# Attention outputs produced already transposed, with 64 columns of ones beside the values

## The edit

The values become the weights, with 64 columns of ones beside them (`val` is laid out value, ones, value, so that even heads have ones behind and odd heads ones ahead), and the probabilities are streamed as 512 (self) or 256 (cross) columns. The product comes out with the head's 64 dimensions on one half of the partitions and the sum, repeated 64 times, on the other. The steps `a_ot` and `b_ot` are gone. `a_div` and `b_div` take reciprocals of 64 partitions by 256 elements and multiply. The rests `a_otlo`, `b_otlo` and the normalisation `a_norm` are made by GpSimd in place of VectorE; the normalised tokens go straight into `xr` and `x1` is gone. The fetches of the last stage have a set of buffers for each of the six batches, and its results buffers of their own. The load of the constants `same` and `columns` is issued by SyncE in place of ScalarE. The orders of all engines and the banks are drawn up anew; the list of TensorE ends with `7.c_expert:7`, and `7.idle` steps are no more.

```diff
-        val = sb("val", [P, NT, HKV, VW])
+        val = sb("val", [P, NT * HKV // 2, 3, DH])
...
+        def with_ones(t, n, rows):
+            return t[0:rows, n // 2, n % 2:n % 2 + 2, :].rearrange("p a d -> p (a d)")
+
+        def with_sums(n):
+            return (slice(0, DH), slice(DH, P)) if n % 2 == 0 else (slice(DH, P), slice(0, DH))
...
             def a_pv(b, g, p):
...
-                for it in range(NT):
-                    for h in range(2):
-                        c = (it * 2 + h) * VW
-                        for jt in range(NT):
-                            ins_ = mm(o[:, c:c + VW], prob[p][:, jt, h * N + it * P:h * N + (it + 1) * P],
-                                      val[:, jt, g, :], start=(jt == 0), stop=(jt == NT - 1))
+                for jt in range(NT):
+                    ins_ = mm(o[:, :], with_ones(val, jt * HKV + g, P), prob[p][:, jt, :], start=(jt == 0), stop=(jt == NT - 1))
...
-            def a_ot(b, g):
-                pe.wait_ge(done["a_div"], nth("a_div", b, g, 1))
-                o = take(("a_ot", b, g))
-                for p in range(2):
-                    ins_ = turn(o, lambda it: att[:, it, 2 * p:2 * p + 2, :], p)
-                ins_.then_inc(done["a_ot"], 1)
...
             def b_pv(b, p):
...
+                for h in range(2):
+                    for jt in range(NT + 1):
+                        m = P if jt < NT else NC_
+                        ins_ = mm(o[:, h * N:(h + 1) * N], with_ones(valx, jt * HX + 2 * p + h, m),
+                                  probx[0:m, jt, h * N:(h + 1) * N], start=(jt == 0), stop=(jt == NT))
...
-            def over_sum(dst, o, rd):
-                o4 = o[:, 0:2 * NT * VW].rearrange("p (t h d) -> p t h d", t=NT, h=2)
-                link(v.reciprocal(rd[:], o4[:, :, :, DH]))
-                return v.tensor_tensor(dst, o4[:, :, :, 0:DH], rd[:].unsqueeze(3).to_broadcast([P, NT, 2, DH]), ALU.mult)
-
             def a_div(b, g, p):
                 if p == 0 and (b, g) != (0, 0):
-                    dve.wait_ge(done["a_ot"], nth("a_ot", b, g - 1) if g else nth("a_ot", b - 1, HKV - 1))
+                    dve.wait_ge(done["a_otlo"], nth("a_otlo", b, g - 1) if g else nth("a_otlo", b - 1, HKV - 1))
                 o = filled("a_pv", b, g, p)
-                over_sum(att[:, :, 2 * p:2 * p + 2, :], o, rden[p]).then_inc(done["a_div"], 1)
+                rows, sums = with_sums(g)
+                dst = [att_t[h * DH:(h + 1) * DH, p, :] for h in range(2)]
+                for h in range(2):
+                    ins_ = v.reciprocal(dst[h], half(o, h)[sums])
+                link(ins_)
+                for h in range(2):
+                    ins_ = v.tensor_tensor(dst[h], half(o, h)[rows], dst[h], ALU.mult)
+                ins_.then_inc(done["a_div"], 1)
...
+            def a_otlo(b, g):
+                pool.wait_ge(done["a_othi"], nth("a_othi", b, g))
+                tt(att_lo[:], att_t, att_hi[:], ALU.subtract).then_inc(done["a_otlo"], 1)
+
+            def b_otlo(b):
+                pool.wait_ge(done["b_othi"], nth("b_othi", b))
+                tt(attx_lo[:], attx_t, attx_hi[:], ALU.subtract).then_inc(done["b_otlo"], 1)
...
-        yg = [t[:].rearrange("p j n -> p (j n)") for t in prob]
-        kept = [x_t, x_n]
+        yg = [t[:].rearrange("p h n -> p (h n)").bitcast(F32) for t in (*t1, *t2)]
+        yg += [t[:].rearrange("p j n -> p (j n)") for t in prob]
+        kept = [t[1][:, 2 * i:2 * i + 2, :].bitcast(F32) for t in (k1, k2) for i in range(2)] + [x_t[:], x_n[:]]
+        result = [t[:].rearrange("p t h d -> p t (h d)") for t in (att, rot_s[0])]
```

More of the change, by code:

```diff
@@ L29 @@
 MASKED = 3e38
-VW = DH + 1
 NS = 6
@@ new lines @@
+        1.a_scores:1:0:1/E 1.a_scores:1:1:0/C 1.a_scores:1:1:1/B 1.a_mrow:2/D 1.a_pv:1:0/E 1.a_turn:3/C 1.a_pv:1:1/B
+        0.b_max:0/A 1.a_scores:2:0:0/D 1.a_scores:2:0:1/G 1.a_scores:2:1:0/E 1.a_scores:2:1:1/F 1.a_pv:2:0/D
+        1.a_max:3:0/G 2.a_turn:K/E 1.a_max:3:1/B 1.a_max:3:2/F 1.a_max:3:3/C 0.b_max:1/A 0.b_max:2/G 1.a_wo:1
+        1.a_mrow:3/B 1.a_pv:2:1/F 0.b_max:3/C 1.a_scores:3:0:0/B 1.a_scores:3:0:1/D 1.a_scores:3:1:0/A
+        1.a_scores:3:1:1/G 1.a_pv:3:0/B 1.a_pv:3:1/F 1.a_wo:2 2.a_proj:V/D 2.a_proj:0/C 2.a_proj:1/A 0.b_mrow/G
@@ new lines @@
+        1.a_wo:3 2.a_turn:0/E 2.a_proj:2/B 2.a_turn:1/F 0.b_scores:0:0/D 0.b_scores:0:1/C 0.b_scores:0:2/G
+        2.a_max:0:0/A 2.a_max:0:1/B 2.a_proj:3/D 0.b_pv:0/C 2.a_max:0:2/G 0.b_scores:1:0/E 0.b_scores:1:1/A
+        0.b_scores:1:2/B 2.a_max:0:3/D 2.a_max:1:0/F 2.a_max:1:1/G 2.a_max:1:2/E 0.b_pv:1/A 2.a_mrow:0/B 2.a_max:1:3/C
+        1.b_ct/D 3.a_proj:K/F 2.a_scores:0:0:0/B 2.a_scores:0:0:1/G 1.b_cproj/A 2.a_mrow:1/D 0.b_wo/E
+        2.a_scores:0:1:0/B 2.a_scores:0:1:1/C 1.b_zt/G 2.a_turn:2/D 2.a_pv:0:0/E 2.a_pv:0:1/B 1.b_cturn/C 1.b_proj:q/A
@@ new lines @@
+        2.a_max:2:0/G 1.b_proj:k/F 2.a_scores:1:0:0/E 2.a_scores:1:0:1/B 2.a_scores:1:1:0/D 2.a_scores:1:1:1/E
+        2.a_pv:1:0/C 2.a_turn:3/B 2.a_pv:1:1/G 1.b_proj:v/D 2.a_max:2:1/E 3.a_turn:K/A 2.a_max:2:2/C 2.a_max:2:3/G
+        2.a_max:3:0/D 2.a_wo:0 2.a_max:3:1/B 2.a_max:3:2/E 2.a_max:3:3/C 2.a_mrow:2/G 0.c_x2t/D 1.b_turn:q/G 2.a_wo:1
+        2.a_scores:2:0:0/B 2.a_scores:2:0:1/A 2.a_scores:2:1:0/D 2.a_scores:2:1:1/E 0.c_gate/C 1.b_maxc:0/F
+        2.a_mrow:3/B 1.b_turn:k/A 2.a_pv:2:0/D 2.a_pv:2:1/G 0.c_count/E 1.b_maxc:1/B 2.a_scores:3:0:0/C
@@ new lines @@
+        2.a_scores:3:0:1/F 2.a_scores:3:1:0/D 2.a_scores:3:1:1/C 2.a_pv:3:0/F 2.a_pv:3:1/G 2.a_wo:2 1.b_max:0/D
+        3.a_proj:V/C 1.b_max:1/B 1.b_max:2/A 1.b_max:3/F 3.a_proj:0/D 3.a_proj:1/C 3.a_proj:2/G 1.b_mrow/B
+        3.a_proj:3/A 3.a_turn:0/F 3.a_turn:1/D 2.a_wo:3 1.b_scores:0:0/C 1.b_scores:0:1/B 1.b_scores:0:2/E
+        3.a_max:0:0/G 3.a_max:0:1/A 3.a_max:0:2/C 3.a_max:0:3/B 1.b_pv:0/E 3.a_max:1:0/F 1.b_scores:1:0/G
+        1.b_scores:1:1/A 1.b_scores:1:2/C 3.a_max:1:1/B 3.a_mrow:0/G 3.a_max:1:2/D 3.a_max:1:3/A 1.b_pv:1/C
@@ new lines @@
+        3.a_scores:0:0:0/G 3.a_scores:0:0:1/E 3.a_scores:0:1:0/F 3.a_scores:0:1:1/G 4.a_proj:K/E 3.a_turn:2/F 2.b_ct/C
+        3.a_pv:0:0/G 1.b_wo/B 3.a_mrow:1/D 3.a_pv:0:1/A 2.b_zt/E 3.a_max:2:0/C 2.b_cproj/D 3.a_scores:1:0:0/G
+        3.a_max:2:1/F 3.a_max:2:2/A 3.a_max:2:3/E 3.a_scores:1:0:1/B 3.a_scores:1:1:0/C 3.a_scores:1:1:1/G
+        2.b_proj:q/B 3.a_turn:3/C 3.a_pv:1:0/G 4.a_turn:K/F 3.a_mrow:2/A 3.a_pv:1:1/E 2.b_proj:k/D 2.b_cturn/G
+        1.c_x2t/C 3.a_wo:0 2.b_proj:v/A 3.a_max:3:0/E 3.a_max:3:1/F 2.b_turn:q/B 1.c_gate/C 3.a_scores:2:0:0/A
@@ new lines @@
+        3.a_wo:1 3.a_scores:2:0:1/E 3.a_max:3:2/F 3.a_max:3:3/G 3.a_scores:2:1:0/C 3.a_scores:2:1:1/A 3.a_pv:2:0/E
+        3.a_mrow:3/B 3.a_pv:2:1/C 2.b_maxc:0/A 2.b_maxc:1/F 1.c_count/G 3.a_scores:3:0:0/B 3.a_scores:3:0:1/E
+        3.a_scores:3:1:0/D 3.a_scores:3:1:1/B 3.a_pv:3:0/A 3.a_pv:3:1/E 2.b_turn:k/D 4.a_proj:V/B 3.a_wo:2
+        4.a_proj:0/C 4.a_proj:1/G 4.a_proj:2/F 2.b_max:0/A 2.b_max:1/B 2.b_max:2/E 2.b_max:3/D 4.a_turn:0/C
+        4.a_proj:3/G 3.a_wo:3 4.a_max:0:0/A 2.b_mrow/B 4.a_turn:1/F 4.a_max:0:1/E 4.a_max:0:2/D 4.a_max:0:3/B
@@ new lines @@
+        5.a_proj:K/C 2.b_scores:0:0/A 2.b_scores:0:1/E 2.b_scores:0:2/D 4.a_max:1:0/A 4.a_max:1:1/G 4.a_max:1:2/E
+        4.a_mrow:0/B 2.b_pv:0/D 4.a_scores:0:0:0/B 4.a_scores:0:0:1/F 4.a_scores:0:1:0/A 4.a_scores:0:1:1/G
+        2.b_scores:1:0/B 2.b_scores:1:1/F 2.b_scores:1:2/D 4.a_max:1:3/A 4.a_pv:0:0/E 4.a_mrow:1/G 4.a_turn:2/B
+        2.b_pv:1/F 3.b_ct/D 4.a_pv:0:1/A 4.a_max:2:0/G 4.a_scores:1:0:0/E 4.a_scores:1:0:1/C 3.b_cproj/D
+        4.a_scores:1:1:0/F 4.a_scores:1:1:1/B 2.b_wo/E 4.a_turn:3/C 4.a_max:2:1/A 4.a_pv:1:0/F 3.b_zt/G 4.a_max:2:2/B
@@ new lines @@
+        4.a_wo:0 5.a_turn:K/E 4.a_max:2:3/A 4.a_max:3:0/D 4.a_max:3:1/G 4.a_pv:1:1/F 4.a_mrow:2/B 3.b_proj:q/A
+        2.c_x2t/B 3.b_proj:k/C 4.a_scores:2:0:0/F 4.a_scores:2:0:1/D 4.a_scores:2:1:0/G 4.a_scores:2:1:1/F
+        4.a_pv:2:0/D 4.a_pv:2:1/G 4.a_max:3:2/E 3.b_cturn/F 4.a_wo:1 4.a_max:3:3/B 3.b_proj:v/D 4.a_mrow:3/G
+        2.c_gate/E 3.b_turn:q/B 4.a_wo:2 3.b_turn:k/A 4.a_scores:3:0:0/D 4.a_scores:3:0:1/F 4.a_scores:3:1:0/G
+        4.a_scores:3:1:1/E 2.c_count/C 3.b_maxc:0/D 4.a_pv:3:0/F 3.b_maxc:1/B 4.a_pv:3:1/G 5.a_proj:V/E 5.a_proj:0/D
@@ new lines @@
+        5.a_scores:1:0:0/F 5.a_scores:1:0:1/G 3.b_pv:1/C 5.a_max:2:1/B 5.a_scores:1:1:0/D 5.a_scores:1:1:1/F
+        5.a_max:2:2/A 5.a_max:2:3/G 5.a_turn:3/E 5.a_pv:1:0/D 4.b_ct/C 3.b_wo/F 5.a_pv:1:1/B 4.b_zt/A 4.b_cproj/G
+        5.a_max:3:0/D 5.a_max:3:1/C 6.a_turn:K/F 5.a_wo:0 4.b_proj:q/E 4.b_proj:k/A 5.a_max:3:2/B 3.c_x2t/D
+        5.a_mrow:2/C 4.b_proj:v/G 4.b_cturn/F 5.a_max:3:3/C 5.a_wo:1 3.c_gate/G 5.a_scores:2:0:0/D 5.a_mrow:3/B
+        5.a_scores:2:0:1/C 5.a_scores:2:1:0/E 4.b_turn:q/G 5.a_scores:2:1:1/D 5.a_pv:2:0/B 5.a_pv:2:1/C 3.c_count/F
@@ new lines @@
+        5.a_scores:3:0:0/E 5.a_scores:3:0:1/D 5.a_scores:3:1:0/B 5.a_scores:3:1:1/E 5.a_pv:3:0/D 4.b_turn:k/C
```

(145 more changed lines are left out.)

443 lines of the change are left out of this document (164 added, 279 removed).

## The computation

```python
# self-attention: q, k get a rotary embedding first
dots = jnp.einsum('bhid,bhjd->bhij', q, k) * SCALE
attn = jax.nn.softmax(dots, axis=-1)
out = jnp.einsum('bhij,bhjd->bhid', attn, v)
out = out.transpose(0, 2, 1, 3).reshape(b, n, HEADS * DIM_HEAD)
return out @ Wo + bo
...
# cross-attention: q, k normalised; keys are 77 context rows and the 256 tokens
attn = jax.nn.softmax(attn, axis=-1)
out = jnp.einsum('bhij,bhjd->bhid', attn, v)
out = out.transpose(0, 2, 1, 3).reshape(b, m, INNER)
return out @ Wo.T + bo
...
x = _layernorm(x + _L0_attn_ref(...))
x = _layernorm(x + _L0_xattn_ref(ctx_768, x, ...))
x = _layernorm(x + _L0_ffn_ref(x, ...))
```

## The kernel as it stood

| | before |
|---|---|
| time, median of 3 runs | 637.83 us (637.21 to 638.17) |
| time of the profiled execution | 636.33 us |
| its span | 634.5 us |
| TensorE matmul busy | 613.2 us (97%), 4804 instructions |
| VectorE busy | 490.0 us (77%), 1202 |
| ScalarE busy | 374.5 us (59%), 734 |
| GpSimd busy | 233.6 us (37%), 233 |
| chain that ended last | PE 84%, DVE 9%, POOL 3%, issue 2% |

### One profiled run, no edit

How to read it: one execution, slowest core, us unless ns; L and a number is a source line. 1 busy time by engine, 2 the same in 40 slices (tenths; PEclk the granted TensorE clock), 3 DMA queues, 4 the chain that set the end, 5 groups by cost and what they waited for, 6 DMA issues and landing times.

```text
span 634.5 us, 13558 instructions
## 1 busy us (share of the span) xinstructions
PE 613.2 (97%) x4804; PEld 573.7 (90%) x4804; DVE 490.0 (77%) x1202; ACT 374.5 (59%) x734; POOL 233.6 (37%) x233
## 2 busy tenths in 40 slices
PE   6799899999999999999999999999999999999998
PEld 4689889999999989999999999989999989889895
DVE  4895799397978787977888888889699983674573
ACT  3896477357745675558645784567367654673332
POOL 6963540045234332424162334250423400314661
DMA  7340000001000001001010100100001234443342
GB/s 265 105 137 1 17 20 1 3 18 39 2 35 18 23 18 35 18 2 39 2 51 2 26 23 26 40 17 1 36 6 35 92 97 130 150 139 103 109 137 97
DMA packets 30593, 33.55 MB, mean 53 GB/s; under 512 B 5208, under 2 KB 26880, under 8 KB 30528
## 3 DMA queue, kind: packets, MB, share of 16 engines
q1 hardware_dynamic: 26880, 25.41, 12.7%
q0 software_dynamic: 2304, 6.29, 3.0%
q10 hardware_dynamic: 1344, 0.99, 0.5%
HBM read 20.46 MB, written 12.06 MB: 51 GB/s over the span
## 4 chain that ended last, share of the span: by engine, by line
PE 84%; DVE 9%; POOL 3%; issue 2%; DMA 1%; ACT 1%; DVEq 0%; ACTq 0%; POOLq 0%; SPq 0%
PE bank_C L788 3%; PE bank_F L788 3%; PE bank_G L788 2%; PE bank_Y L811 2%; PE bank_Y L812 2%; PE bank_Y L813 2%; PE bank_A L788 2%; PE bank_E L788 2%; DVE mx L1467 2%; PE bank_D L919 2%; PE bank_B L788 2%; PE bank_G L919 2%; PE bank_D L788 2%; PE bank_G L703 1%; DVE t L1458 1%
## 5 line engine op out<-in xcount | busy, mean ns | idle before, releaser
L1290 POOL TENSOR_TENSOR rot_c<-rot_c,rot_s 128x512 f32<-128x512 f32 x40 | 51.7, 1296 | 93.2 <-DVE rot_s L1450 92.6
L1340 POOL TENSOR_TENSOR ri<-ss,half_neg 128x8 f32<-128x8 f32 x16 | 26.2, 1646 | 31.6 <-DVE ss L1531 31.1
L811 PE MATMUL bank_Y<-w_hi,att_hi 128*128 128x256 f32 x128 | 37.4, 292 | 0.0
L812 PE MATMUL bank_Y<-w_lo,att_hi 128*128 128x256 f32 x128 | 36.2, 283 | 0.0
L813 PE MATMUL bank_Y<-w_hi,att_lo 128*128 128x256 f32 x128 | 36.1, 282 | 0.0
L1360 POOL DMA_INDIRECT prob<-ys,row_at x24 | 23.1, 962 | 27.2 <-DMA ys<-rot_s 17.6
L1357 POOL DMA_INDIRECT xs<-arena,row_at x12 | 11.9, 993 | 44.9 <-DVE row_at L1686 42.1
L788 PE MATMUL bank_C<-val,prob 128*128 128x65 f32 x208 | 25.0, 273 | 0.0
L788 PEld LDWEIGHTS bank_C<-val,prob 128*128 128x128 f32 x208 | 24.3, 192 | 0.3 <-ACT prob L1126 0.3
L811 PEld LDWEIGHTS bank_Y<-w_hi,att_hi 128*128 128x128 f32 x128 | 24.2, 189 | 0.1
L812 PEld LDWEIGHTS bank_Y<-w_lo,att_hi 128*128 128x128 f32 x128 | 24.2, 189 | 0.1
(11 more groups left out here) (869 smaller groups left out, 2466.5 us busy)
## 6 DMA issues: line engine op xcount, KB each, us to landing
k<-xs SPq DMA_DIRECT2D x32, 128.0 KB, 2.0
ys<-rot_s SPq DMA_DIRECT2D x16, 256.0 KB, 2.2
x_n<-x_dram SPq DMA_DIRECT2D x8, 256.0 KB, 2.7
arena<-ex_dram SPq DMA_DIRECT2D x4, 512.0 KB, 3.9
x_t<-x_t_dram SPq DMA_DIRECT2D x7, 256.0 KB, 2.7
arena<-q_dram SPq DMA_DIRECT2D x2, 512.0 KB, 7.1
arena<-o_dram SPq DMA_DIRECT2D x2, 512.0 KB, 8.0
xs<-same SPq DMA_DIRECT2D x8, 128.0 KB
```

What stands on the lines that cost most here:

```text
L811: mm(o, l_hi, r_hi, start=(g == 0 and it == 0 and p == 0), stop=False, skip_group_check=True)
L812: mm(o, l_hi, r_lo, start=False, stop=False, skip_group_check=True)
L1290: tt(rot[n % 2], rot[n % 2], rot_s[n % 2][:].rearrange("p t h d -> p (t h) d"), ALU.add).then_inc(done["a_rot"], 1)
L1340: tt(ri[n][:], ss[n][:], half_neg[:], ALU.pow).then_inc(done["b_ri"], 1)
```

## Timing with the edit

Change in run time: +36.2%.

The changed kernel takes 866.24 us (864.62 to 867.74, 4 runs) against 637.52 us before (635.62 to 638.17): ratio 1.3616, 95% interval 1.3585 to 1.3648. The profiled execution's span is 862.6 us, against 634.5 before.

The account below looks back on a forecast made before the run. The prediction took TensorE to set the pace in the steady part, with VectorE close behind after the change. From 637.8 us it took 12 us for TensorE's lighter work and 10 us at the end: 616 us, range 600 to 638.

Parts of the forecast that it names:

- I price all four at 0.41: VectorE, each of 80 divisions: two reciprocals and two multiplications over 256 elements a partition, each priced at 0.41 us.
- term of +84 us for the 80 divisions: VectorE: work added by replacing narrow reciprocals and multiplications with two wide ones of each per division, +84 us.
- The rival: VectorE: 256-element reciprocals run at several cycles an element, 1.2 us each; some 670 us of work, kernel near 700; slower 0.20.
- TensorE loses about 22 us: TensorE: 40 turns of attention outputs go (17.6 us) and streaming saves 5 us, together about 22 us.
- The price of a product: TensorE, self-attention product: four matmuls of 512 columns at about 0.43 us, 1.72 us against 1.78 before.
- the saving of 5 us by streaming: TensorE: 0.06 us saved in each of 64 products, about as little in 16 cross-attention products, 5 us together.
- Waits will take back nearly half: I keep 12: Steady part: VectorE close behind TensorE, so waits take back nearly half of TensorE's 22 us; 12 us gained.
- 10 us at the end: End of kernel: six buffers let GpSimd's gathers run early and matmuls that only filled waits go, 10 us gained.
- about 50: VectorE's net added work: +84 us for divisions, -27 for subtractions, about -6 for normalisation, on 490 us.

## Afterwards

### Why the prediction was wrong

**The main cause.** The change lets VectorE take reciprocals of 64 partitions by 256 elements, 160 times, in place of 80 of four elements each. One takes 1.754 us. That is 281 us of work on an engine that had some 15 us in each 100 to spare; VectorE's busy time went from 490 to 768 us, it was busy 94 to 96 of each 100 us in the middle of the kernel, and the kernel went from 637.5 to 866.2 us. Between 100 and 500 us TensorE now stood idle for 85 us, 73 of them in waits that VectorE ended. With a plain operation of the same shape in place of each reciprocal, and nothing else changed, the kernel took 649.0 us: 217 of the 229 us are theirs.

**The step that failed: "I price all four at 0.41".** The prediction gave two reciprocals and two multiplications of each division the price of a plain operation over 256 elements. For the multiplications that was right (0.423 us). Its term of +84 us for the 80 divisions came to about +300: 281 us of reciprocals and 68 of multiplications, less the 48 of before. For the reciprocal, 0.41 us was the price of another operation: no trace had a wide one, and the narrow one, 0.18 us for four elements, is nearly all fixed cost, so it says little about the rate. Reciprocals of 128 and of 256 elements took 0.953 and 1.754 us: 0.15 us and 6.26 ns an element, where the time of a plain operation on two inputs grows from 0.42 us at 256 elements to 0.68 at 512, by 1.0 ns an element. A closer look at the kernel before would have leant the right way: its reciprocal of four elements from PSUM took about 0.18 us, while a tensor_tensor of eight elements that also read PSUM took 0.166. The trace of the kernel before also has a reciprocal of two elements, though not from PSUM:

```profile
L1661 DVE RECIPROCAL share<-top 128x2 f32<-128x2 f32 x6 | 1.0, 166 | 0.2
```

Two more elements added 13 ns. By these two rows, as an estimate, an element costs some 6.5 ns and 256 of them some 1.8 us; two so narrow rows from different memories are a weak ground, but a warning. The Trainium skill ("VectorE: DVE Perf Modes", section "First, the fixed hardware budget") says that the reciprocal is an iterative divide with a repeat count of 8 on two of the engine's slices. That fits with a dear element; the factor that the runs show is about 6.

**The rival was named and priced too low.** The prediction named a wide reciprocal that runs at several cycles an element as the strongest way to a slower kernel. That is what happened, but at 1.754 us and not the 1.2 that it gave, and it had left slower only a chance of 0.20. The end it gave, near 700 us, went by 670 us of VectorE work; with 768 us of work and the waits beside it the time was 866.

**What the mechanism cost beyond the work.** The time is 98 us over VectorE's busy time. The start and the end, in which VectorE was not full, hold 57 us of it (22.5 us of VectorE's idle time in the first 100 us, 34.4 behind 750 us). TensorE's mean clock also fell, to 0.895 from 1.00: one product's four matmuls, behind a wait of 1.94 us, took 3.21 us with the clock at 0.50 for most of them, and 1.88 at the full clock. But this followed VectorE: halving the width of the reciprocals took 105 us from VectorE, 104 from the kernel, and raised the mean clock to 0.933.

**"TensorE loses about 22 us."** Its work did shrink. In the variant with the division by the sum replaced by one scaling pass, where VectorE again has 490 us of work, TensorE was busy 17 us less than before. By line, its turns took 20.6 us less than before (64.6 to 43.9) and the matmuls whose result nobody reads 7.3 less (13.1 to 5.8); the rest of its work took some 11 us more, at a mean clock of 0.978 and not 1.00. The price of a product was right: its four matmuls of 512 columns added 1.72 us to the chain in many places, as predicted. But before, half of the products on the chain (29 of 59) had added 1.73 us, and the prediction went by one of 1.78. So the saving of 5 us by streaming was not there: all products with the values together kept TensorE busy for 166.6 us, against 167.0 before. The dropped turns are the gain.

**"Waits will take back nearly half: I keep 12", and 10 us at the end.** These two gains made up the forecast of 616 us, and they would have failed even with reciprocals at 0.41 us: with constants in their place the kernel took 649.0 us. At that load VectorE was busy 93 to 96 in each 100 us between 100 and 500 us; its busy time was 66 us above the kernel before, where the prediction had about 50. With only one pass in each division the kernel took 634.1 us, the kernel before within a part in 500: of the 17 us that TensorE was busy less, 14.5 came back as idle time. GpSimd, which had got the low parts (1.27 us each, 0.68 on VectorE) and the normalisation (1.23 us for 128x256, 0.41 on VectorE), is a part of it: shortening the low parts gave 8 us back in the kernel with constants. In the one-pass kernel between 100 and 500 us, the waits that ended on VectorE (4.5 us) and ScalarE (4.0) are the larger ones, with 0.5 on GpSimd. No run takes these apart further.

The end of the kernel was not the 10 us that the prediction took it for. From the last self-attention output product to the end of the span it took 114.7 us before and 107.4 with one pass, but the new order has two more expert products and two more turns ahead of that point (some 6.5 us, worked out from 24 matmuls of 0.12 us each and 0.44 us a turn). That leaves about 1 us, and the two turns of cross-attention that are gone from the end are as much. The six buffers did not let the gathers run early: the first one started at 577.5 us, against 577.1 before, both behind the write of the results that they read. What the shared buffers had cost by the trace was two waits of GpSimd, 2.0 and 0.8 us.

### What to carry to other kernels

Before an operation is widened, price it at the new width: a time at four elements is mostly fixed cost, and an operation of another kind over the same shape is no stand-in. Here a product that delivers each sum 64 times over let the turns go, some 20 us of TensorE's time, and made VectorE invert every copy; the kernel before inverted each sum once.

A move from a full engine to one at 85% is only as good as what the second can still take. In the changed kernel, with VectorE busy for 89% of the span, each microsecond of its work cost a microsecond of the kernel (105 to 104, 211 to 217); from there, with VectorE at 86% of the span, another 66 us were worth 15.
